# A one-core macaron layer: token-number product by GpSimd, gate and up matmuls ahead of the first tile, half a shared expert between the ranks

## The chip, the cores and the metric

The kernel runs on one core of a Trainium2 chip. The metric is the device time of one execution in microseconds, the median of several. Engines: TensorE (PE in the rows, PEld its weight load), VectorE (DVE), ScalarE (ACT), GpSimd (POOL) and SyncE (SP), which issues DMAs.

## The reference

A macaron block: half a mixture-of-experts layer, attention, half a mixture-of-experts layer again, with the same weights, each behind a layer norm without scale. B = 4 batches of 512 tokens, width 256; 16 routed experts of width 128, two per token, and a shared expert; three attention heads whose softmax runs over the queries.

```python
def ffn(x):                              # x: tokens x 256
    scores = sigmoid(x @ gate_w)
    selected = top_k(scores + expert_bias, 2)
    w = scores[selected] / (sum of the two + 1e-20)
    shared = (silu(x @ shared_gate_w) * (x @ shared_up_w)) @ shared_down_w
    routed = sum over e of comb[:, e] * ((silu(x @ g_e) * (x @ u_e)) @ down_e)
    return shared + routed

x = x + 0.5 * ffn(layernorm(x))
x = x + attention(layernorm(x))          # mean over heads @ fc_w.T + fc_b
x = x + 0.5 * ffn(layernorm(x))
```

## The kernel before

All in fp32 by three passes: an operand is split into a rounded high part (fp32r) and a low remainder, and a product is three TensorE matmuls (high by high, high by low, low by high; `three_pass`). The high part is a cast by ScalarE, the low part a subtraction by VectorE or GpSimd. So each of the 17 weight blocks (16 experts and the shared one, 128 x 768) is loaded by SP into one of six places, cast by ScalarE (`split_weight` in `act_program`), and subtracted by VectorE (blocks 0, 1, 2, 14, 15, 16) or GpSimd (the rest, in the order of their numbers). SP reloads a place when its low part is done. Below, a cast or a subtraction of this kind is called a rounding of its block, with the engine that does it.

The program has a front (norm of all tokens, router, ranks of the tokens within their experts, the list of tiles), a first FFN loop over 47 tiles of 128 gathered rows, attention with the front of the second FFN woven in, and the second FFN loop. Each engine has its own program (`pe_program`, `act_program`, `dve_program`, `pool_program`, `sp_program`), written out in order by hand; they meet at semaphores. The change lies between the ranks and step 33 of the first loop.

**From ranks to the first gather.** VectorE chooses two experts per token in two halves; TensorE counts ranks by matmuls (`rank_tokens`, half of the tokens each, the second waiting for the second choice). VectorE makes each pair's place (`list_tiles`, `slots`), counts tiles (`count_experts`), and marks for each of 32 pair groups the tile (`pick_tiles`, L1601, one operation of 128 x 1536 fp16 in `pick_tile`) and the lane (`pick_lanes`, L1608, four operations). The tile marks are multiplied by the token's number (`scale_tokens`, L989, 16 ScalarE operations in place); TensorE multiplies marks and lanes (`index_tokens`, 32 small matmuls in four groups, into a part of bank 6), VectorE casts the result to `gather_at` (`indexed`, L1620), and GpSimd issues an indirect DMA for each tile (`load`, L2145). The first one also waits for GpSimd's own low parts up to block 11; blocks 12 and 13 follow between the third and the fourth.

**The first loop.** In step s TensorE transposes tile s (L438), multiplies tile s - 1 by gate and up, transposes tile s - 3's product (L718) and multiplies tile s - 4 by its down weights (banks 5 and 7 in turn); ScalarE and VectorE split each result into high and low. `between1(s)` and `mid1(s)` put other work at chosen steps.

**The shared expert** is computed densely. Batches 0 and 1 go as a whole ahead of the loop or in its steps 0 and 1 (`shared_gu`, `shared_silu`, `shared_mul`, `shared_hi`, `shared_lo`, `shared_y`, `shared_sink`); batches 2 and 3 as four pieces of 256 tokens in the loop (`piece_gu`, 12 matmuls of 256 columns; `piece_silu`, `piece_mul`, `piece_hi`, `piece_lo`; `piece_y`, 6 matmuls; `piece_sink`, which adds it to x), all in bank 6 (FRONT_BANK). `PIECE_STEPS = (3, 10, 17, 24)` are the steps of `piece_gu`, with the down product three steps later. Six `fold`s (weight products for attention, L627) share bank 6 with them, five in the steps of `FOLD_STEPS`. The routing weights (`routing_weights`) are made by VectorE right behind the index cast.

## Time and profile before

| | us |
|---|---|
| median of 3 runs | 502.56 (502.23 to 504.35) |
| the profiled execution | 501.38 |
| its span, first to last instruction | 500.1 |
| TensorE busy | 439.3 (88%) |
| VectorE busy | 341.6 (68%) |
| GpSimd busy | 277.0 (55%) |
| ScalarE busy | 270.1 (54%) |

The mean granted TensorE clock is 0.961 of 2.4 GHz. The page has sums for the whole span; the change touches some 40 us of it, so the timelines of each engine, in order of time, and tables of windows are read beside it. In a timeline a row is one instruction or several merged ones: start, duration, engine, line, what it writes and reads, count, and in brackets the idle time ahead of it and what ended it.

### The profile page before, as it was taken

The numbers are of one execution on the slowest core, as the hardware profiler recorded it, in microseconds if no ns is written. First come the engines' busy times: TensorE is split into PE (matmuls) and PEld (weight loads), VectorE is DVE, ScalarE is ACT, GpSimd is POOL, SyncE is SP. The second block draws the span as 40 slices with busy tenths as digits, with TensorE's granted clock in tenths as the row PEclk, the third lists the DMA queues.
The fourth block names the chain that finished last, engine by engine and source line by source line (L and its number), as shares of the span: only waits on it lengthen the run. The fifth ranks groups of instructions, "written<-read, shape, count | busy, mean of one in ns | idle before, by whom it ended". The sixth has DMA issues, their size and how long they took to land. (4 is left out here: it accounts for less than half of the span.)

```text
span 500.1 us, 10186 instructions
## 1 busy us (share of the span) xinstructions
PE 439.3 (88%) x2963; PEld 392.6 (78%) x2963; DVE 341.6 (68%) x1068; ACT 270.1 (54%) x728; POOL 277.0 (55%) x322
## 2 busy tenths in 40 slices
PE   1676799998889999999999999989979879999982
PEld 1345699998877889978888888978868677899962
DVE  5579676565774765367557775675685788777778
ACT  4886356665666545445444454535435654677750
POOL 5383855446753853475425746748657167366660
PEclk9987599999999999999999999999998989999995
DMA  8662256554662200021000201104001556466967
GB/s 293 251 216 83 82 180 208 183 169 145 190 155 72 76 2 1 2 63 33 24 10 22 65 22 54 58 1 145 30 23 68 161 193 224 150 196 194 306 220 252
DMA packets 44468, 60.33 MB, mean 121 GB/s; under 512 B 6080, under 2 KB 36800, under 8 KB 44416
## 3 DMA queue, kind: packets, MB, share of 16 engines
q1 hardware_dynamic: 34688, 37.11, 23.2%
q0 software_dynamic: 7584, 20.98, 13.5%
q10 hardware_dynamic: 2144, 1.60, 1.0%
q8 instruction: 27, 0.44, 0.4%
q14 instruction: 25, 0.20, 0.2%
HBM read 34.75 MB, written 24.91 MB: 119 GB/s over the span
## 5 line engine op out<-in xcount | busy, mean ns | idle before, releaser
L2185 POOL TENSOR_TENSOR e_sp<-raw,e_sp 128x512 fp32r<-128x512 f32 x48 | 62.3, 1298 | 64.7 <-ACT e_sp L1215 63.9
L432 PE MATMUL bank<-v_sp,e_sp 128*128 128x256 f32 x576 | 77.7, 285 | 2.4 <-DVE x_sb L1771 2.0
L432 PEld LDWEIGHTS bank<-v_sp,e_sp 128*128 128x128 f32 x576 | 75.0, 192 | 6.2 <-issue 2.8
L432 PE MATMUL bank<-g_sp,xT 128*128 128x512 f32 x288 | 75.9, 399 | 0.3 <-DVE g_sp L1757 0.3
L1236 ACT ACTIVATE raw<-bank,softmax_row 128x512 f32<-128x512 f32 x48 | 33.2, 692 | 54.9 <-DVE softmax_row L1934 54.5
L2145 POOL DMA_INDIRECT raw<-xn_dram,gather_at x47 | 45.6, 970 | 31.1 <-PE bank L438 24.9
L2110 POOL DMA_INDIRECT pair_dram<-raw,slot_i x47 | 46.0, 980 | 26.7 <-ACT raw L1101 23.4
L432 PEld LDWEIGHTS bank<-g_sp,xT 128*128 128x128 f32 x288 | 52.2, 191 | 9.9 <-DVE g_sp L1757 0.7
L432 PE MATMUL bank<-w_hi,e_sp 128*128 x188 | 51.4, 297 | 0.8 <-DVE e_sp L1740 0.8
L1934 DVE TENSOR_REDUCE softmax_row<-bank 128x1 f32<-128x512 f32 x48 | 32.9, 686 | 25.0 <-PE bank L432 24.5
L1740 DVE TENSOR_TENSOR e_sp<-bank,e_sp 128x128 fp32r<-128x128 f32 x94 | 27.2, 289 | 33.1 <-ACT e_sp L1071 33.0
L432 PE MATMUL bank<-w_hi,xt_late 128*128 x188 | 46.1, 308 | 1.9 <-DVE xt_late L1744 1.2
L1950 DVE SCALAR_TENSOR_TENSOR v_sp<-bank,softmax_row,v_sp 128x256 fp32r<-128x256 f32 x48 | 23.2, 484 | 35.1 <-ACT v_sp L1246 35.1
L432 PE MATMUL bank<-b_sp,xT 128*128 128x256 f32 x288 | 44.2, 289 | 3.1 <-DVE v_sp L1950 2.8
L432 PE MATMUL bank<-w_hi,xT 128*128 x188 | 45.9, 307 | 0.7 <-DVE xT L1744 0.6
L432 PEld LDWEIGHTS bank<-b_sp,xT 128*128 128x128 f32 x288 | 37.9, 190 | 5.5 <-DVE v_sp L1950 4.9
L1089 ACT ACTIVATE raw<-bank 128x128 f32<-128x128 f32 x94 | 26.2, 279 | 25.0 <-PE bank L432 24.8
L432 PEld LDWEIGHTS bank<-w_hi,e_sp 128*128 128x128 f32 x188 | 35.8, 191 | 3.3 <-issue 2.0
L1071 ACT CAST e_sp<-bank 128x128 fp32r<-128x128 f32 x94 | 25.4, 270 | 21.0 <-PE bank L718 20.8
L432 PE MATMUL bank<-xT,a_sp 128*128 128x512 f32 x144 | 35.6, 394 | 0.5 <-DVE xT L1695 0.5
L432 PEld LDWEIGHTS bank<-w_hi,xt_late 128*128 128x128 f32 x188 | 33.0, 193 | 3.3 <-issue 2.9
L1750 DVE TENSOR_TENSOR raw<-raw,bank 128x128 f32<-128x128 f32 x94 | 27.0, 287 | 12.0 <-ACT raw L1089 8.2
(310 smaller groups left out, 1103.4 us busy)
## 6 DMA issues: line engine op xcount, KB each, us to landing
stage<-slab_dram SPq DMA_DIRECT2D x47, 136.0 KB
y_dram<-stage SPq DMA_DIRECT2D x47, 128.0 KB, 2.5
late_pair<-pair_dram SPq DMA_DIRECT2D x16, 256.0 KB, 4.4
slab_dram<-stage SPq DMA_DIRECT2D x17, 136.0 KB
stage<-in_w_pack SPq DMA_DIRECT2D x6, 384.0 KB, 5.1
stage_more<-in_w_pack SPq DMA_DIRECT2D x6, 384.0 KB, 3.5
x_sb<-in_x SPq DMA_DIRECT2D x4, 512.0 KB, 7.4
xn_dram<-xn_all SPq DMA_DIRECT2D x4, 512.0 KB, 5.0
```

The lines of the kernel that those rows point to most:

```text
L432: m = pe.matmul(dst, lhs[k][l], rhs[k][r], start=(first and k == 0 and i == 0), stop=(last and k == n - 1 and i == 2), skip_group_check=True)
L1071: act.copy(ht_rows[:, v % 2, 0], bank[HT_BANK][:, 0:P]).then_inc(s_hT_hi, 1)
L1089: act.activation(h_buf[:, g % 2, :], bank[GU_BANKS[g % 2]][:, 0:F], ACT.Silu).then_inc(s_silu, 1)
L1236: act.activation(e32[:, i, :], bank[S_BANKS[i]][:], ACT.Exp, bias=row_max[:, i, :], accum_out=row_sum[:, i, :]).then_inc(s_exp, 1)
L1740: dve.tensor_tensor(ht_rows[:, v % 2, 1], bank[HT_BANK][:, 0:P], ht_rows[:, v % 2, 0].bitcast(F32), ALU.subtract).then_inc(s_hT_lo, 1)
L1750: dve.tensor_tensor(h_buf[:, g % 2, :], h_buf[:, g % 2, :], bank[GU_BANKS[g % 2]][:, F:GU], ALU.mult).then_inc(s_act, 1)
L1934: dve.tensor_reduce(row_max[:, i, :], bank[S_BANKS[i]][:], AX, ALU.max, negate=True).then_inc(s_max, 1)
L1950: dve.scalar_tensor_tensor(out=v_sp[:, i, 1, :], in0=bank[V_BANK][:, 0:H], scalar=row_inv[:, i, :], in1=v_sp[:, i, 0, :].bitcast(F32), op0 ...
L2110: pool.indirect_dma_start(pair_dram, bass.IndirectOffsetOnAxis(ap=tile_id[:, j % (TOPK * NT):j % (TOPK * NT) + 1].bitcast(U32), axis=0), y ...
L2145: pool.indirect_dma_start(row_buf[0][:, n % ROWS, :], None, xn_dram, bass.IndirectOffsetOnAxis(ap=gather_at[:, n:n + 1], axis=0)).then_inc ...
L2185: pool.tensor_tensor(e_sp[:, i, 1, :], e32[:, i, :], e_sp[:, i, 0, :].bitcast(F32), ALU.subtract).then_inc(s_e_lo, 1)
```

## The change

- The product of tile marks and token numbers is one GpSimd operation over all 1536 columns, behind GpSimd's low part of block 11 and ahead of that of block 12, which now comes before the gathers. `index_tokens` waits for the whole of it in its first group.
- ScalarE, without the scalings, casts block 11 ahead of the second silu, and 14, 15, 12 and 13 right behind it; block 16 comes last.
- The first half (gate) of shared expert batch 0 is multiplied between the two rank groups.
- `piece_gu(0)`, in bank 7, goes ahead of `index_tokens`, `piece_gu(1)` between the down product of batch 0 and the first tile. The rest of pieces 0 and 1 follows in steps 1 to 4 and 4 to 7, pieces 2 and 3 start at steps 16 and 24. Folds 1 and 4 move from steps 15 and 32 to 13 and 33.
- Waits: the down product of tile 1 waits for piece 0's sum, as both use bank 7; `piece_silu` waits for the product ahead of it, as both use `piece_h`; the first gather waits for block 12's low part.
- On VectorE the cast of the slots and the first product of the routing weights stand behind the index cast, the rest of the weights behind the first tile's split in step 0; `shared_mul(0, 1)` moves behind the first product of the weights.

The diff; left out are two hunks that only put `PIECE_BANKS[p]` for `FRONT_BANK` in `piece_mul`, `piece_lo` and `piece_sink`.

```diff
     Y_BUFS = PAIRS
-    FOLD_STEPS = (8, 15, 22, 29, 32)
+    FOLD_STEPS = (8, 13, 22, 29, 33)
     LAST_FOLD = HEADS * 2 - 1
...
     FOLD_PLACE = (0, 1, 0, 1, 0, 0)
-    PIECE_STEPS = (3, 10, 17, 24)
+    PIECE_GUS = {16: 2, 24: 3}
+    PIECE_SILUS = {1: 0, 4: 1, 17: 2, 25: 3}
+    PIECE_TURNS = {2: 0, 5: 1, 18: 2, 26: 3}
+    PIECE_YS = {3: 0, 6: 1, 19: 2, 27: 3}
+    PIECE_SINKS = {4: 0, 7: 1, 20: 2, 28: 3}
+    FOLDS_BEFORE_PIECE = {2: 2, 3: 3}
+    PIECES_BEFORE_FOLD = (2, 2, 3, 4, 4, 4)
     PIECES = 2 * (B - EARLY_SHARED)
...
         TURNED = FRONT_BANK
+        PIECE_BANKS = (SIDE_BANK, FRONT_BANK, FRONT_BANK, FRONT_BANK)
         logits_all = bank[SIDE_BANK][:, BANK - NT * E:]
...
 
-            def shared_gu(r, b):
+            def shared_gu(r, b, halves=(0, 1)):
                 c = r * B + b
...
                     pe.wait_ge(s_xt_lo, DONE[1])
-                for half, done in ((0, s_sg), (1, s_su)):
+                for half in halves:
+                    done = (s_sg, s_su)[half]
                     if c == B and half == 1:
...
                     pe.wait_ge(s_lane, c + 1)
-                    pe.wait_ge(s_token, (c + 1) * CHUNK // TOPK)
+                    pe.wait_ge(s_token, 1)
                     for n in range(c * CHUNK, (c + 1) * CHUNK):
...
                 pe.wait_ge(s_fold_lo, n)
-                pe.wait_ge(s_ssink, 2 * EARLY_SHARED + min(n + 1, PIECES))
+                pe.wait_ge(s_ssink, 2 * EARLY_SHARED + PIECES_BEFORE_FOLD[n])
                 for e in range(KH):
...
                 if p == 0:
+                    pe.wait_ge(s_counted, 1)
+                    pe.wait_ge(s_score, 1)
+                elif p == 1:
                     pe.wait_ge(s_indexed, 1)
                 else:
-                    pe.wait_ge(s_fold_lo, p)
+                    pe.wait_ge(s_ssink, 2 * EARLY_SHARED + p)
+                    pe.wait_ge(s_fold_lo, FOLDS_BEFORE_PIECE[p])
                 for side in range(2):
...
                     rhs = [[front_x[0][b][:, part, k, at] for part in range(2)] for k in range(KH)]
-                    m = three_pass(bank[FRONT_BANK][:, side * PAIR:(side + 1) * PAIR], lhs, rhs)
+                    m = three_pass(bank[PIECE_BANKS[p]][:, side * PAIR:(side + 1) * PAIR], lhs, rhs)
                 m.then_inc(s_sg, 1)
...
                 for q in range(2):
-                    m = three_pass(bank[FRONT_BANK][:, q * H:(q + 1) * H],
+                    m = three_pass(bank[PIECE_BANKS[p]][:, q * H:(q + 1) * H],
                                    [[piece_hT[:, part, q * P:(q + 1) * P] for part in range(2)]],
...
                             else:
-                                pe.wait_ge(s_wlo_pool, splits_by(LAST_SPLIT - 2, False))
-                                pe.wait_ge(s_weights, 1)
+                                pe.wait_ge(s_wlo_pool, splits_by(LAST_SPLIT - 1, False))
+                                pe.wait_ge(s_slots, 2)
                         if r == 1 and g == 1:
...
                             pe.wait_ge(s_ssink, 2 * B + 6)
-                        if r == 0 and LAST_SPLIT - 1 <= g + 1 <= LAST_SPLIT:
-                            pe.wait_ge(s_wlo_pool, splits_by(g + 1, False))
+                        if r == 0 and g + 1 == LAST_SPLIT:
+                            pe.wait_ge(s_wlo_pool, splits_by(LAST_SPLIT, False))
                         if r == 0 and g + 1 in LATE_SPLITS.values():
...
                             pe.wait_ge(s_score, 1)
+                            pe.wait_ge(s_ssink, 2 * EARLY_SHARED + 1)
                         elif d == 0 and r == 1:
...
             rank_tokens(0, False)
+            pe.wait_ge(s_pair_lo, FRONT_PAIRS)
+            shared_gu(0, 0, (0,))
             rank_tokens(0, True)
-            shared_gu(0, 0)
+            shared_gu(0, 0, (1,))
             shared_gu(0, 1)
             pack_experts()
+            piece_gu(0)
             index_tokens(0)
             shared_y(0, 0)
+            piece_gu(1)
 
...
                     shared_y(0, 1)
-                if s in PIECE_STEPS:
-                    piece_gu(PIECE_STEPS.index(s))
-                if s - 3 in PIECE_STEPS:
-                    piece_y(PIECE_STEPS.index(s - 3))
+                if s in PIECE_GUS:
+                    piece_gu(PIECE_GUS[s])
+                if s in PIECE_YS:
+                    piece_y(PIECE_YS[s])
                 if s in FOLD_STEPS:
...
 
-            def scale_tokens(t0, t1):
-                act.wait_ge(s_picked, 1)
-                for t in range(t0, t1):
-                    flat = pick_tile[:, t].rearrange("p k n -> p (k n)")
-                    act.activation(flat, flat, ACT.Copy, scale=token_no[:, t:t + 1]).then_inc(s_token, 1)
-
             def keep_score(r):
...
                 act.wait_ge(s_sg, EARLY_SHARED + p + 1)
-                act.activation(piece_h, bank[FRONT_BANK][:, 0:PAIR], ACT.Silu).then_inc(s_ssilu, 1)
+                act.wait_ge(s_smul, EARLY_SHARED + p)
+                act.activation(piece_h, bank[PIECE_BANKS[p]][:, 0:PAIR], ACT.Silu).then_inc(s_ssilu, 1)
 
...
                 act.wait_ge(s_sy, 2 * EARLY_SHARED + p)
-                act.copy(piece_hT[:, 0], bank[FRONT_BANK][:, PAIR:2 * PAIR]).then_inc(s_shi, 1)
+                act.copy(piece_hT[:, 0], bank[PIECE_BANKS[p]][:, PAIR:2 * PAIR]).then_inc(s_shi, 1)
 
...
             shared_silu(0, 0)
-            scale_tokens(0, NT)
+            split_weight(LOADED[11])
             shared_silu(0, 1)
+            for n in LOADED[12:-1]:
+                split_weight(n)
             shared_hi(0, 0)
-            split_weight(LOADED[11])
-            for n in LOADED[12:]:
-                split_weight(n)
             shared_hi(0, 1)
+            split_weight(LOADED[-1])
 
...
             def mid1(s):
-                if s - 1 in PIECE_STEPS:
-                    piece_silu(PIECE_STEPS.index(s - 1))
-                if s - 2 in PIECE_STEPS:
-                    piece_hi(PIECE_STEPS.index(s - 2))
+                if s in PIECE_SILUS:
+                    piece_silu(PIECE_SILUS[s])
+                if s in PIECE_TURNS:
+                    piece_hi(PIECE_TURNS[s])
                 if s - 1 in FOLD_STEPS:
...
                 dve.tensor_copy(gather_at[:], index).then_inc(s_indexed, 1)
+                dve.tensor_copy(slot_i[:], slot[:]).then_inc(s_slots, 1)
 
...
                 if r == 0:
-                    dve.tensor_copy(slot_i[:], slot[:]).then_inc(s_slots, 1)
                     dve.wait_ge(s_score, 1)
+                    dve.tensor_tensor(work[:, :, t0:t1], picks[r][:, :, t0:t1],
+                                      score[:, t0:t1].unsqueeze(1).to_broadcast([P, TOPK, t1 - t0, E]),
+                                      ALU.mult).then_inc(s_slots, 1)
+                    yield
+                    dve.wait_ge(s_slots, 2)
                 elif t1 == NT:
                     dve.wait_ge(s_score, 2)
-                chained(dve.tensor_tensor(work[:, :, t0:t1], picks[r][:, :, t0:t1],
-                                          score[:, t0:t1].unsqueeze(1).to_broadcast([P, TOPK, t1 - t0, E]), ALU.mult))
+                if r == 1:
+                    chained(dve.tensor_tensor(work[:, :, t0:t1], picks[r][:, :, t0:t1],
+                                              score[:, t0:t1].unsqueeze(1).to_broadcast([P, TOPK, t1 - t0, E]), ALU.mult))
                 chained(dve.tensor_reduce(weight[:, :, t0:t1], work[:, :, t0:t1], AX, ALU.add))
...
             pick_lanes(3)
-            shared_mul(0, 1)
             shared_lo(0, 0)
             indexed(0)
-            run(routing_weights(0, 0, NT))
+            first_weights = routing_weights(0, 0, NT)
+            next(first_weights)
+            shared_mul(0, 1)
             shared_sink(0, 0)
...
             def between1(s):
+                if s == 0:
+                    run(first_weights)
                 if s == 1:
...
                     split_weight(LATE_SPLITS[s])
-                if s - 1 in PIECE_STEPS:
-                    piece_mul(PIECE_STEPS.index(s - 1))
-                if s - 2 in PIECE_STEPS:
-                    piece_lo(PIECE_STEPS.index(s - 2))
+                if s in PIECE_SILUS:
+                    piece_mul(PIECE_SILUS[s])
+                if s in PIECE_TURNS:
+                    piece_lo(PIECE_TURNS[s])
                 if s - 1 in FOLD_STEPS:
...
             def mid1(s):
-                if s - 4 in PIECE_STEPS:
-                    piece_sink(PIECE_STEPS.index(s - 4))
+                if s in PIECE_SINKS:
+                    piece_sink(PIECE_SINKS[s])
 
...
                     pool.wait_ge(s_xn_out, 16 * B)
-                    pool.wait_ge(s_wlo_pool, splits_by(LAST_SPLIT - 2, False))
+                    pool.wait_ge(s_wlo_pool, splits_by(LAST_SPLIT - 1, False))
                     pool.wait_ge(s_wlo_dve, splits_by(5, True))
...
                     if n == FIRST_ROWS:
-                        split_weight(LAST_SPLIT - 1)
                         split_weight(LAST_SPLIT)
...
                     split_weight(n)
+            pool.wait_ge(s_picked, 1)
+            flat = pick_tile[:].rearrange("p t k n -> p t (k n)")
+            pool.tensor_tensor(flat, flat, token_no[:].unsqueeze(2).to_broadcast([P, NT, TOPK * TILE_COLS]),
+                               ALU.mult).then_inc(s_token, 1)
+            split_weight(LAST_SPLIT - 1)
 
```

## Rows read from the trace of the kernel before

**Rows 1.** The page's 40 equal slices of 12.5 us, busy tenths of TensorE.
```profile
PE   1676799998889999999999999989979879999982
```

**Rows 2.** Windows: busy us and count by engine, granted clock, DMA share, GB/s.
```profile
40.00:50.00 10.00, 6.15 (x50) 4.46 (x50) 9.53 (x16) 7.26 (x21) 2.03 (x2) 0.84 0.23 79
50.00:60.00 10.00, 6.97 (x30) 5.88 (x30) 5.93 (x15) 4.05 (x8) 8.22 (x7) 0.50 0.26 79
60.00:70.00 10.00, 9.30 (x71) 8.86 (x70) 8.00 (x19) 5.03 (x19) 6.74 (x8) 0.92 0.57 168
```

**Rows 3.** Timeline of TensorE, ranks to step 3: start, us, line, operation, idle before.
```profile
35.15 0.29 PE L564 MATMUL bank<-choice,before 128*128 128x128 f16 x1 [2.33 <-DVE choice L1414]
...
49.65 0.58 PE L432 MATMUL bank<-w_hi,v_sp 128*128 128x256 f32 x1 [0.69 <-DVE v_sp L1340]
...
54.56 0.69 PE L438 MATMUL bank<-ident,raw 128*128 128x128 f32 x2 [1.98 <-DMA raw<-xn_dram,gather_at]
56.17 0.69 PE L438 MATMUL bank<-ident,raw 128*128 128x128 f32 x2 [0.93 <-DMA raw<-xn_dram,gather_at]
56.99 0.58 PE L432 MATMUL bank<-w_hi,xT 128*128 x1
...
63.26 0.38 PE L432 MATMUL bank<-w_hi,xT 128*128 x1 [0.57 <-DVE xT L1744]
```

**Rows 4.** Timeline of VectorE, tile picks to slot cast.
```profile
40.96 1.75 DVE L1601 TENSOR_TENSOR pick_tile<-tile_at,tile_sb 128x1536 f16<-128x1536 f16 x1
...
46.07 2.33 DVE L1608 TENSOR_TENSOR pick_lane<-bank,lane 128x1024 f16<-128x1024 f32 x2
...
48.93 0.67 DVE L1340 TENSOR_TENSOR v_sp<-bank,v_sp 128x512 fp32r<-128x512 f32 x1
49.52 0.18 DVE L1620 CAST gather_at<-bank 128x48 uint32<-128x48 f32 x1
49.64 1.07 DVE L1624 CAST slot_i<-slot 128x32 int32<-128x32 f32 x1
```

**Rows 5.** Timeline of VectorE, a routing-weight reduction and piece 0's three operations.
```profile
51.34 0.69 DVE L1630 TENSOR_REDUCE weight<-route 128x32 f32<-128x512 f32 x1
...
67.26 0.43 DVE L1358 TENSOR_TENSOR bank<-bank,raw 128x256 f32<-128x256 f32 x1
...
69.53 0.42 DVE L1362 TENSOR_TENSOR v_sp<-bank,v_sp 128x256 fp32r<-128x256 f32 x1
...
72.10 0.68 DVE L1370 SCALAR_TENSOR_TENSOR x_sb<-bank,x_sb 128x512 f32<-128x512 f32 x1
```

**Rows 6.** Timeline of GpSimd, low parts of blocks and gathers.
```profile
39.04 1.84 POOL L2019 TENSOR_TENSOR w_lo<-stage_more,w_hi 128x768 fp32r<-128x768 f32 x1
48.85 1.82 POOL L2019 TENSOR_TENSOR w_lo<-stage_more,w_hi 128x768 fp32r<-128x768 f32 x1 [7.97 <-ACT w_hi L938]
51.55 1.22 POOL L2145 DMA_INDIRECT raw<-xn_dram,gather_at  x1 [0.87 <-POOL w_lo L2019]
...
59.16 0.97 POOL L2145 DMA_INDIRECT raw<-xn_dram,gather_at  x1 [0.27 <-POOL w_lo L2019]
```

**Rows 7.** Timeline of ScalarE, the scalings.
```profile
42.74 4.35 ACT L989 ACTIVATE pick_tile<-pick_tile,token_no 128x96 f16<-128x96 f16 x16 [3.41 <-DVE pick_tile L1601]
```

**Rows 8.** GpSimd's groups by form: shapes, count | busy us, mean ns | idle before.
```profile
L2104 POOL TENSOR_TENSOR xT<-xT 128x1024 fp32r<-128x1024 f32 x1 | 2.4, 2379 | 0.0
```

**Rows 9.** Timeline of GpSimd in the front.
```profile
7.43 0.93 POOL L2036 TENSOR_SCALAR shift<-moments 128x4 f32<-128x4 f32 x1
...
11.55 0.23 POOL L2036 TENSOR_SCALAR shift<-moments 128x4 f32<-128x4 f32 x1
```

**Rows 10.** Timeline of TensorE, step 9 and piece 1's gate and up.
```profile
75.41 0.27 PE L718 MATMUL bank<-ident,raw 128*128 128x128 f32 x1
...
78.20 0.40 PE L432 MATMUL bank<-xT,w_hi 128*128 128x256 f32 x2
...
79.65 0.27 PE L718 MATMUL bank<-ident,raw 128*128 128x128 f32 x1
```

## What the change should do to the time

> **What bounds the kernel now.** I read the page first: from its fourth slice to its last but one TensorE is busy nine tenths or more in nearly every slice, and it dips twice ahead of that, in slices 3 to 5 [rows 1]. A change pays if it takes work out of the dense part or shortens the dip. The change works on the dip and on the nine steps behind it, so I went to the windows from 40 to 70 us [rows 2]: TensorE is busy 6.15 and 6.97 of 10 us, VectorE 9.53 of the first ten, and the granted clock is 0.50 from 50 to 60, the 1.2 GHz level, before it comes back. The timelines give the order [rows 3 to 6]. VectorE carries the routing: tile picks, lane picks, the cast of the gather's indices at 49.52. GpSimd then still has a weight rounding, 48.85 to 50.67, and sends the first gather at 51.55; it lands and TensorE turns the first tile at 54.56. Two more roundings stand ahead of the fourth gather, 59.16. TensorE waits, and works at half clock. From step 9 on (75.41) TensorE is the bound, so all that brings step 9 forward, and every matmul taken out behind it, is a gain to the end: later stages hang on the same loop. The GpSimd-paced steps past 30 start from TensorE's turns, so they move with it.
>
> **Part 1, the product of tile mark and token number.** Sixteen ScalarE scalings, 4.35 us together [rows 7], become one GpSimd operation over 1536 elements of 16 bits. No row shows 16 bits on GpSimd with two inputs. Its 32-bit rows give 1.82 us for 768 elements and 2.379 for 1024, 2.18 ns each over a base of 0.14, so 3.5 us [rows 6, 8]. Bounds: half the time per element 1.8, twice 6.9. I take 3.5: nothing in the rows says that a width changes GpSimd's loop. ScalarE's freed time moves roundings 11 to 13 and 14, 15 up; these wait for DMAs long landed or landing, and nobody queues behind them.
>
> **Part 2, a new neighbour.** As ScalarE's rounding 11 no longer stands behind the scalings, GpSimd's half of it follows at once on rounding 10, which ends at 40.88 [rows 6]: 1.82 us, to 42.70. At 40.96 VectorE starts the tile picks, 1.75 us, with both inputs in SBUF [rows 4]. The rows show that these two engines exclude each other in such pairs: the cast of the slots, SBUF to SBUF, took 1.07 us where the cast ahead of it, from PSUM, took 0.18; it began inside GpSimd's rounding and ended with it, 50.71 against 50.67 [rows 4, 6]. The other way round, a GpSimd operation that takes 0.23 us took 0.93 where a VectorE rounding ran [rows 9]. The Trainium skill (SBUF — State Buffer, Who interferes with whom) says that a VectorE operation with two SBUF inputs and a GpSimd one that reads SBUF share a port pair that the first to issue holds for its whole instruction. By that rule rounding 11, issued 0.1 us earlier, holds the picks back; the trace agrees in the cast, 1.07 us. Without that sentence the rows alone say the same, so the picks run 42.70 to 44.45, 1.74 us late. Bounds of the delay: 0 (VectorE is served between the roundings) and 1.8.
>
> **Part 3, to the first gather.** The product starts at 44.45 and ends at 47.95. Lane picks end at 48.40 [rows 4], now 50.14. The index product needs both, so the product is covered by 2.2 us of picks; if it takes over 5.7 us that cover is gone. Behind the last picks only one VectorE operation of the shared expert, 0.67 [rows 4], is left ahead of the index cast (the other one, about as long, moves behind): cast 50.81 to 50.99. Rounding 12, which the first gather now waits for as well, follows the product, 47.95 to 49.77, and is over by then, so the first gather goes out 0.3 us after the cast, at 51.3 against 51.55: 0.25 earlier only. With no hold-up it would be 49.65, 1.9 earlier. The fourth gather has one rounding ahead of it instead of two, 57.1 against 59.16.
>
> **Part 4, TensorE ahead of the first tile.** Half of shared expert 0 goes into the 2.33 us in which TensorE waits for the second ranks [rows 3]: its six matmuls of 512 columns fit at full clock and reach past by some 0.2 us at half; it keeps the engine fed, so the ranks may also run faster. I count 0 (bounds -0.3 to +0.3). Piece 0's gate and up, 1.44 us at full clock [rows 10], stand ahead of the index product. They wait for the expert count and the kept scores, both done when the tile picks start, and the index product queued behind them waits for the token product anyway: hidden. Piece 1's stand between the shared down product and the first turn. That stretch had twelve products from 49.65 to 52.58 (54.56 less the wait), at half clock, some 2.6 us without the tail of the last one, then 1.98 us of waiting for the gather [rows 3]. Starting at 50.8, down product and piece end at 53.7 at full clock, ahead of the gather's landing (51.3 + 3.0 = 54.3), or at 56.0 at half. TensorE has less to do between 42.7 and 47.9 than it had, so I take it near half: first turn at 55.7, 1.1 late. The first gate and up product came 2.43 us behind the first turn, 1.61 of it the second gather [rows 3]; that is now there, so I take 1.2: 56.9, level with 56.99 (bounds 55.1 to 58.4).
>
> **Part 5, steps 1 to 8.** From 56.99 to 75.41 were 18.42 us. TensorE loses piece 0's gate and up (1.44), and the down product of shared expert 1 runs at 1.44 instead of 2.6, as the clock is back some us earlier; it gains piece 1's down product (6 of the 12 matmuls, 0.72): 1.9 less, 2.4 with the 0.57 wait at 63.26. But VectorE stood at 8.00 of 10 us there [rows 2], and gets a second piece in these steps, 0.43 + 0.42 + 0.68 = 1.53, and the routing weights, a reduction of 0.69 and five small ones, behind the first tile [rows 5]. ScalarE's copy of piece 0 now waits for VectorE's product at the end of step 1, with the second tile's silu queued behind it; and TensorE's down product of tile 1, in step 5, waits for VectorE's sum of piece 0, whose bank it takes, with every later step queued behind. Neither wait stands in the trace of before; each is worth 0 to one such operation, 0.7. So of 1.9 to 2.4 I take 0.9 (bounds 0 to 2.4). Step 9: 75.41 - 0.1 - 0.9 = 74.4.
>
> **Part 6, behind step 9.** Piece 1 is gone from the dense loop: 1.44 + 0.72 = 2.16, in full, as TensorE is at nine tenths and over there [rows 1]. Folds at 13 and 33 cost what they cost at 15 and 32, and pieces 2 and 3 what they cost; fold 1's loads go out at step 8 as before and have four steps, over 5 us, against six. Fold 0's loads wait for the routing weights and the third turn; the latter is the later one in both kernels. SP's last weight load waits for rounding 11, which is earlier.
>
> **Sum.** 1.0 + 2.16 = 3.2 us. Profiled execution 501.38 - 3.2 = 498.2; it lies 1.18 under the median of the three runs, 502.56, so 499.4 for the median.
>
> **Rivals.** (a) VectorE is served between roundings 10 and 11, or comes before: first gather at 49.65, TensorE's first turn bound by its own queue near 54, so 1.2 of the 1.7 arrives: 498.2. For it: the picks are ready within 0.1 us of the gap, earlier if the ranks run at full clock. Against: GpSimd's roundings follow each other with no gap in the trace (the row of 39.04 has no idle time ahead of it) [rows 6]. (b) VectorE becomes the bound in steps 1 to 8 and TensorE gets nothing of part 5, or the first turn comes at 56.0 and over: step 9 at 76.4, 1.0 later than before, and only 2.16 - 1.0 = 1.2 is left, 501.4. For it: the 8.00 of 10; against: VectorE has ends of waits there that can be filled. (c) Slower: 16 bits are slow on GpSimd. The index product then starts with the product's end. At 6.9 us the first gate and up come 1.1 late, 500.6; past about 9 us the gain is gone; at 12 us the first gate and up are 6.2 late: 6.2 - 0.9 - 2.16 = 3.1 slower, 505.7. For it: no row has 16 bits; against: 12 us would be 3.5 times the time per element of the rows. (d) The change works but the later GpSimd-paced steps eat it: against it, those gathers wait on TensorE's turns; inside (b)'s chance.
>
> **How the numbers follow.** Forecast 0.42, its own range 498.6 to 500.6; (a) 0.25, (b) 0.22, (c) 0.11, of which 0.05 over 505. Half a per cent, 2.5 us, is about what a measurement of this kernel can tell from no change: below 500.05 lie (a) and three quarters of the forecast, 0.57; above 505.1 only (c)'s far part, 0.05; between, 0.38. The range runs from half a microsecond beyond (a) to (b)'s far side: 497.3 to 502.3.
>
> **What would show it.** Part 2: the tile picks last 3.5 us or start late, beside a rounding. Part 1: the product's duration. Part 3: first gather near 51.3, fourth near 57. Part 4: granted clock from 50 to 60 above 0.50 and first turn near 55.7. Part 5: step 9 at 74.4, VectorE over 8.5 of 10 us from 58 to 68. Part 6: no piece's gate and up between steps 9 and 15, and a constant lead from there to the end. It is wrong if the lead at step 9 isn't the lead at the end, or if the product outlasts the lane picks.

## The result, and the profile after

The changed kernel took 497.05 us (495.25 to 498.29) where the kernel before, beside it, took 502.69 (502.23 to 504.35): a ratio of 0.988 with an interval of 0.984 to 0.992, or 5.64 us less. The forecast was 499.4, 3.2 us less; the time lies just below the lower end of its range, 497.3. The profiled execution took 495.25 us with a span of 494.0, 6.1 less than before.

First the page of the changed kernel, TensorE's busy time and its 40 slices, which answer to [rows 1]: the dip is still there, and TensorE has 432.5 us of work instead of 439.3.

```profile
PE 432.5 (88%) x2963; PEld 386.7 (78%) x2963; DVE 340.1 (69%) x1068; ACT 265.7 (54%) x712; POOL 282.2 (57%) x323
...
PE   1585899999789999999999999989969879999972
```

The same windows as in [rows 2], with the same columns:

```profile
40.00:50.00 10.00, 4.61 (x54) 4.20 (x54) 9.89 (x17) 2.88 (x5) 9.13 (x5) 0.88 0.36 118
50.00:60.00 10.00, 7.57 (x53) 6.58 (x53) 7.92 (x19) 3.62 (x11) 8.18 (x8) 0.95 0.32 94
60.00:70.00 10.00, 9.83 (x80) 9.45 (x80) 9.01 (x26) 6.56 (x25) 6.35 (x7) 1.00 0.61 175
```

TensorE has less to do between 40 and 50, yet from 50 on it runs at a granted clock of 0.95 where [rows 2] had 0.50, and from 60 on it is busy 9.83 of 10 us. The timelines of the changed kernel tell how, each one beside its group of before. VectorE, from the tile picks on [rows 4], and a low part in the first steps:

```profile
40.78 1.87 DVE L1613 TENSOR_TENSOR pick_tile<-tile_at,tile_sb 128x1536 f16<-128x1536 f16 x1
...
48.48 0.21 DVE L1632 CAST gather_at<-bank 128x48 uint32<-128x48 f32 x1
48.60 0.23 DVE L1633 CAST slot_i<-slot 128x32 int32<-128x32 f32 x1
...
64.78 0.95 DVE L1288 TENSOR_TENSOR w_lo<-stage_more,w_hi 128x768 fp32r<-128x768 f32 x1
```

GpSimd [rows 6], with the new product in it:

```profile
39.22 5.09 POOL L2040 TENSOR_TENSOR w_lo<-stage_more,w_hi 128x768 fp32r<-128x768 f32 x2
44.27 2.75 POOL L2194 TENSOR_TENSOR pick_tile<-pick_tile,token_no 128x1536 f16<-128x1536 f16 x1
46.98 1.81 POOL L2040 TENSOR_TENSOR w_lo<-stage_more,w_hi 128x768 fp32r<-128x768 f32 x1
49.66 1.22 POOL L2166 DMA_INDIRECT raw<-xn_dram,gather_at  x1 [0.87 <-POOL w_lo L2040]
...
55.49 0.96 POOL L2166 DMA_INDIRECT raw<-xn_dram,gather_at  x1 [0.27 <-POOL w_lo L2040]
...
65.08 1.47 POOL L2166 DMA_INDIRECT raw<-xn_dram,gather_at  x1 [0.52 <-PE bank L445]
```

The first row is roundings 10 and 11 in one: 5.09 us where two take 3.6. In narrower stretches of the timeline each stands alone:

```profile
39.22 1.81 POOL L2040 TENSOR_TENSOR w_lo<-stage_more,w_hi 128x768 fp32r<-128x768 f32 x1
...
40.99 3.31 POOL L2040 TENSOR_TENSOR w_lo<-stage_more,w_hi 128x768 fp32r<-128x768 f32 x1
```

So rounding 10 takes 1.81 us, as it does undisturbed, and rounding 11 takes 3.31. The tile picks lie between the two and last 1.87 us, against 1.75 in [rows 4]: they start while rounding 10 still runs and lose 0.1 us, and it is rounding 11 that stands back, by 1.5 us. So the picks are not late; the first gather goes out at 49.66 instead of 51.55, the fourth at 55.49 instead of 59.16.

TensorE, from the second ranks to step 9 [rows 3, 10]:

```profile
35.23 0.23 PE L572 MATMUL bank<-choice,before 128*128 128x128 f16 x1 [0.88 <-DVE choice L1426]
...
47.16 1.28 PE L624 MATMUL bank<-pick_tile,pick_lane 128*128 128x48 f16 x32 [4.39 <-POOL pick_tile L2194]
48.53 0.58 PE L439 MATMUL bank<-w_hi,v_sp 128*128 128x256 f32 x1
...
51.14 0.40 PE L439 MATMUL bank<-xT,w_hi 128*128 128x256 f32 x2
...
52.70 0.44 PE L445 MATMUL bank<-ident,raw 128*128 128x128 f32 x2
54.22 0.44 PE L445 MATMUL bank<-ident,raw 128*128 128x128 f32 x2 [1.08 <-DMA raw<-xn_dram,gather_at]
55.01 0.38 PE L439 MATMUL bank<-w_hi,xT 128*128 x1 [0.34 <-issue]
...
59.81 0.38 PE L439 MATMUL bank<-w_hi,xT 128*128 x1 [1.00 <-DVE xT L1762]
...
71.48 0.27 PE L730 MATMUL bank<-ident,raw 128*128 128x128 f32 x1
```

The wait for the second ranks is 0.88 instead of 2.33, as half of shared expert 0 fills it. The index product waits 4.39 for GpSimd's product and ends at 48.44; VectorE, behind the last lane pick and one more operation, comes to the index cast at 48.48. So the two paths are level here, and neither has time to spare. Piece 1 (51.14) ends just when the first tile lands, so the first turn, 52.70, has no wait ahead of it. The first gate and up product comes at 55.01 (1.98 earlier than in [rows 3]), step 9 at 71.48 (3.93 earlier than in [rows 10]). The span is 6.1 shorter, 2.2 more than the lead at step 9: about what piece 1's 2.16 of TensorE work behind it gives.

### The profile page after: what moved, and what is told of

Its sections match the earlier page's. It is cut to its first block and busy times, and to the rows that moved or that the text cites. A ratio compares the mean times of both kernels' runs of the same rounds, so it can differ in the third digit from the quotient of the medians.

```text
span 494.0 us, 10179 instructions
## 1 busy us (share of the span) xinstructions
PE 432.5 (88%) x2963; PEld 386.7 (78%) x2963; DVE 340.1 (69%) x1068; ACT 265.7 (54%) x712; POOL 282.2 (57%) x323
```

## The experiments

The runs form three groups, each on one chip with the kernel before beside it; differences are taken within a group. In the second group the changed kernel did not run; its runs are held against the 5.3 to 5.8 us that the changed kernel gains in the other groups. The second ranks start up to 2.0 us apart from run to run (34.34 to 36.31), so the traces are compared from the second ranks on. Medians and ratios to before, then us from the second ranks to the first gather, to the first gate and up product, to step 9 and to the end:

```
                                 median  less than before, ratio [interval]   gather  gate/up  step 9     end
before                                                                        16.40    21.84   40.26  464.95
changed                          497.05  -5.64  0.988 [0.984, 0.992]          14.43    19.78   36.25  458.77
1  changed again                 495.13  -5.31  0.990 [0.987, 0.993]          14.42    19.71   36.24  458.45
1  half behind the ranks         496.06  -4.38  0.990 [0.988, 0.993]          15.99    21.05   38.64  460.87
1  pieces 0, 1 in the loop       498.70  -1.74  0.996 [0.994, 0.998]          14.50    19.81   37.58  461.57
1  product by ScalarE            495.74  -4.70  0.990 [0.987, 0.992]          15.46    20.83   37.35  460.06
2  picks delayed                 498.08  -3.91  0.993 [0.991, 0.995]          16.17    21.61   38.11  461.25
2  product twice                 499.14  -2.85  0.995 [0.993, 0.997]          17.70    22.87   40.51  463.20
2  half behind, rounding 11 late 498.10  -3.89  0.993 [0.991, 0.995]          14.81    19.96   37.17  459.29
2  late low parts                496.15  -5.84  0.989 [0.986, 0.992]          14.52    19.75   36.03  459.61
3  changed again                 495.93  -5.81  0.990 [0.987, 0.992]          14.42    19.76   36.25  458.86
3  half behind the ranks         497.73  -4.01  0.993 [0.991, 0.995]          16.09    21.66   38.14  461.23
3  half behind, rounding 11 late 496.83  -4.91  0.991 [0.988, 0.993]          14.81    19.86   37.51  460.44
3  combination                   498.16  -3.58  0.994 [0.991, 0.996]          14.35    20.09   39.05  462.35
```

Before took 500.44, 501.99 and 501.74 in the three groups. By the intervals a difference from before is good to 1.0 to 1.5 us (2.0 in the first row); up to step 9, three traces of the changed kernel agree within 0.1 us, two of each kernel with the half behind the ranks within 0.7 (0.5 at step 9). Each trace is one execution, and that of the changed kernel is the fastest of its runs all three times, 0.9 to 1.8 us under its median, so a loss read at step 9 can be larger than the loss in the medians. Of the differences from the changed kernel that follow, within a group, only that of the pieces has ratio intervals that don't overlap; the others rest on the traces. Behind step 9, kernels that are the same there differ by up to 1.5 us in what is left (422.1 to 423.6), so the lead at step 9 tells more of the front than the end does.

**The changed kernel again**, as the base of the first group and of the third:

> The changed kernel once more, on the chip of the three kernels below, so that they have a time and a trace beside them. Expected: some 5.6 us under the kernel before; granted clock 1.00 from 34 to 47 us, first gather near 49.7, first turn near 52.7, step 9 near 71.5.

> The changed kernel again, on the chip of the three runs that follow. Both theories: about 5.3 us under the kernel before (ratio near 0.9895), tile picks 1.9 us, beside a rounding of block 10 of about 5.1 us for two.

5.31 and 5.81 us less than before, with the picks at 1.85 and 1.87 us. The result repeats.

**Half of shared expert 0 behind the ranks**, in the first group and the third:

```diff
             rank_tokens(0, False)
-            pe.wait_ge(s_pair_lo, FRONT_PAIRS)
-            shared_gu(0, 0, (0,))
             rank_tokens(0, True)
-            shared_gu(0, 0, (1,))
+            shared_gu(0, 0)
```

> Only the half of shared expert batch 0 goes back behind both ranks. Theory (the half between the ranks keeps the clock up and brings VectorE to the pair of ports first): TensorE idles 2.3 us again, the granted clock falls to 0.50 near 34 us, the second ranks take some 0.3 us longer, the tile picks are ready near 41.0 instead of 40.8, behind the start of GpSimd's rounding 11, and are held to 42.8; first gather near 51.2, total 1.3 to 2.2 us over the changed kernel. Rival (the half is worth its own TensorE time and no more): the picks slip by 0.3, the first gather too, total 0.3 over.

> The half of shared expert 0 back behind the ranks. Theory (the half matters only because it brings the picks in ahead of rounding 11): picks 3.3 us, product 1.5 us late, total 0.9 to 1.5 us over the changed kernel of this call. Rival (the half costs and gives nothing in the total): within 0.3 us of it.

In the medians 0.9 and 1.8 us were lost, the first under the 1.3 to 2.2 expected, the second over the 0.9 to 1.5; by the ratios 0.3 and 1.6, and at step 9 2.4 and 1.9. VectorE's and then GpSimd's timeline of the second of these runs:

```profile
41.08 3.33 DVE L1611 TENSOR_TENSOR pick_tile<-tile_at,tile_sb 128x1536 f16<-128x1536 f16 x1
```

```profile
39.18 3.61 POOL L2038 TENSOR_TENSOR w_lo<-stage_more,w_hi 128x768 fp32r<-128x768 f32 x2
44.49 2.76 POOL L2192 TENSOR_TENSOR pick_tile<-pick_tile,token_no 128x1536 f16<-128x1536 f16 x1 [1.70 <-DVE pick_tile L1611]
...
51.36 1.22 POOL L2164 DMA_INDIRECT raw<-xn_dram,gather_at  x1 [2.35 <-DVE gather_at L1630]
```

This is the hold-up that the prediction had put into the changed kernel: the two roundings take 3.61, undisturbed, and the picks 3.33; the product waits for them, and the first gather is 1.7 us later from the ranks on. What the half changed is small: it keeps TensorE fed, and from 36 to 42 the granted clock is 1.00 instead of 0.54 to 0.73 in the four runs without it; the long product of the second ranks takes 0.43 us instead of 0.64, and the picks start 5.55 us behind the ranks' start, without the half 5.81. Rounding 11 begins 5.67 to 5.77 behind them in all of these runs. A quarter of a microsecond decides which engine asks first.

**The picks delayed**, the half left in place: three tiny VectorE operations ahead of the picks, some 0.4 us together, so that rounding 11 has begun when they start.

```diff
             count_experts()
+            for _ in range(3):
+                chained(dve.memset(hold[:], 0.0))
             pick_tiles()
```

> The changed kernel with three chained fills of one column on VectorE ahead of the tile picks, some 0.4 us. Theory (of the tile picks and rounding 11 the one that is ready first when rounding 10 ends gets the ports, the other waits to the end): the picks are now ready behind the start of rounding 11, last some 3.3 us instead of 1.85 and end 1.7 to 1.9 us later; first gather 1.3 to 1.6 us later. Rival (VectorE comes first whenever it asks at about that time): picks of 1.85 us, all 0.4 us later.

VectorE's row of the picks and GpSimd's rows beside it:

```profile
41.48 3.29 DVE L1614 TENSOR_TENSOR pick_tile<-tile_at,tile_sb 128x1536 f16<-128x1536 f16 x1
```

```profile
39.53 3.62 POOL L2043 TENSOR_TENSOR w_lo<-stage_more,w_hi 128x768 fp32r<-128x768 f32 x2
44.85 2.75 POOL L2197 TENSOR_TENSOR pick_tile<-pick_tile,token_no 128x1536 f16<-128x1536 f16 x1 [1.70 <-DVE pick_tile L1614]
```

A delay of 0.4 us makes the first gather 1.75 later (1.3 to 1.6 was expected) and step 9 1.9 later, and the gain over before falls to 3.9. Order alone, with the half and the clock of the ranks as in the changed kernel, brings the hold-up back: the lengths of the rows show it, and the gain comes close to the 3.2 that had been forecast with it. The forecast's times fit this kernel too: first gather 16.17 us behind the second ranks where it had put 51.3 (16.15), first gate and up product 21.61 where it had put 56.9 (21.75), counted from the second ranks of the kernel before.

**The half behind the ranks and rounding 11 behind the product**, so that nothing can hold the picks, in the second group and the third; beside the edit of the half:

```diff
             for n in range(NW):
-                if n not in DVE_SPLITS and n < LAST_SPLIT - 1:
+                if n not in DVE_SPLITS and n < LAST_SPLIT - 2:
                     split_weight(n)
...
                                ALU.mult).then_inc(s_token, 1)
+            split_weight(LAST_SPLIT - 2)
             split_weight(LAST_SPLIT - 1)
```

> The half of shared expert 0 behind both ranks as in e2, and GpSimd's rounding 11 moved behind the product, so that no GpSimd operation is ready when the tile picks are. Theory (what e2 lost is the wait for the ports): picks of 1.75 to 1.85 us, first gather 1.0 to 1.4 us earlier than in e2, total near 495.3, as the changed kernel. Rival (e2 lost it to TensorE's clock and order): first gather earlier, total as e2, near 496.1.

> The half back behind the ranks, and rounding 11 behind the product, so that nothing can hold the picks. Theory (port order is what the half is worth): picks 1.75 us, total back within 0.5 us of the changed kernel and 0.5 to 1.2 us under the run with the half back alone. Rival (the half is worth its six matmuls in the gap, or the clock it keeps up): total as with the half back alone, 0.9 us or more over the changed kernel.

The picks take 1.75 us again and the first gather is back to within 0.4 us of the changed kernel's. In the third group 0.9 of the 1.8 us comes back, and 0.9 stays: between the two theories, with intervals too wide to weigh them. In the second group the gain over before is 3.89, no more than with the half alone (4.38 and 4.01): there the total is as the rival said, and the theory's 495.3 missed. At step 9 the half alone had cost 2.4 and 1.9; with rounding 11 out of the way 0.9 and 1.3 remain. So the order is one part of what the half is worth, and not the whole. In the trace of the third group's run the first gate and up product is 0.1 late and step 9 1.3 late; the windows show what lies between:

```profile
50.00:54.00 4.00, 2.09 (x15) 1.65 (x14) 2.10 (x5) 1.69 (x3) 3.36 (x4) 0.96 0.29 78
54.00:58.00 4.00, 3.90 (x21) 3.50 (x21) 2.97 (x9) 0.94 (x3) 3.12 (x4) 0.61 0.20 57
```

TensorE was done early with piece 1, waited 1.26 and 0.65 us for the first two gathers, and then had a granted clock of 0.61 in its first steps, where the changed kernel has 1.00 (its rows stand with the next experiment). That the rest of the half's worth is this clock is argued, not shown; in the second group the same kernel has 1.00 there, and most of its 0.9 at step 9 is a wait of 0.61 for a gather at 65.03.

**Pieces 0 and 1 back in the loop**, at steps 3 and 10, with their bank, waits and folds as before:

```diff
-    FOLD_STEPS = (8, 13, 22, 29, 33)
+    FOLD_STEPS = (8, 15, 22, 29, 32)
...
-    PIECE_GUS = {16: 2, 24: 3}
+    PIECE_GUS = {3: 0, 10: 1, 17: 2, 24: 3}
...
-            piece_gu(0)
             index_tokens(0)
             shared_y(0, 0)
-            piece_gu(1)
```

> Only the pieces and folds go back to their steps and bank of before (pieces at 3, 10, 17, 24, folds at 8, 15, 22, 29, 32); the rest of the change stays. Theory (a matmul taken out of the dense loop is worth its time, in full): 2.16 us for piece 1 behind step 9 and 0.7 to 1.4 ahead of it, 2.9 to 3.6 us over the changed kernel. Rival (the pieces also keep TensorE's clock up ahead of the first tile): granted clock 0.50 until some us behind the first turn, 4 to 5 us over.

3.6 us lost in the medians, 3.0 by the ratios: the largest part of the change, at the upper end of the theory's range and short of the rival's. The first gather and the first gate and up product are where they are in the changed kernel (14.50 and 19.81), so the pieces cost nothing ahead of the first tile; step 9 is 1.3 later, and what follows it 1.4 to 1.8 longer than in the three traces of the changed kernel, where 2.16 was expected. Windows of this run, then two of the changed kernel's:

```profile
46.00:50.00 4.00, 3.36 (x41) 3.33 (x42) 3.76 (x8) 0.07 (x1) 3.04 (x3) 0.50 0.01 2
50.00:54.00 4.00, 1.43 (x8) 0.98 (x7) 2.57 (x5) 1.69 (x3) 3.37 (x4) 0.93 0.30 89
54.00:58.00 4.00, 3.90 (x21) 3.50 (x21) 2.67 (x9) 0.65 (x2) 3.12 (x4) 0.60 0.15 48
```

```profile
50.00:54.00 4.00, 3.14 (x21) 2.74 (x20) 2.50 (x6) 1.69 (x3) 3.36 (x4) 0.88 0.24 70
54.00:58.00 4.00, 3.43 (x27) 3.20 (x28) 3.71 (x11) 1.27 (x4) 3.12 (x3) 1.00 0.25 70
```

Without piece 1 TensorE is busy 1.43 of the four us ahead of the first gate and up product (waiting 1.55 and 1.02 for gathers), and its clock in the four behind is 0.60; the changed kernel is busy 3.14 there and then has 1.00. In this pair what fills the gap also pays behind it.

**The product by ScalarE again**, behind the early roundings:

```diff
-            for n in LOADED[12:-1]:
+            for n in LOADED[12:14]:
+                split_weight(n)
+            scale_tokens(0, NT)
+            for n in LOADED[14:-1]:
                 split_weight(n)
...
-            pool.wait_ge(s_picked, 1)
-            flat = pick_tile[:].rearrange("p t k n -> p t (k n)")
-            pool.tensor_tensor(flat, flat, ...)
             split_weight(LAST_SPLIT - 1)
```

> Only the product goes back to ScalarE, 16 scalings, put behind its roundings 14 and 15; roundings 12 and 13 follow the scalings. Theory (the product itself was worth little, it ran beside the lane picks either way): scalings end near 47, rounding 12 on GpSimd near 49.8, first gather near 50.7 instead of 49.7, total 0.5 to 1.0 us over the changed kernel. Rival (the product is the main part of the gain): 2 us and more over.

0.6 us lost in the medians, nothing by the ratios (0.9897 for both), 1.1 at step 9: 4.35 us of ScalarE instead of 2.75 of GpSimd, and ScalarE's cast for the shared expert comes behind it, for which VectorE waits 1.12 us ahead of its low part and the index cast; the first gather is 1.0 later. By its trace the move to GpSimd is worth about a microsecond at step 9; in the total it can't be told from nothing.

**The product twice**, the first time with ones:

```diff
+            pool.tensor_tensor(flat, flat, ones[:, 0:TOPK * TILE_COLS]..., ALU.mult).then_inc(s_twice, 1)
+            pool.wait_ge(s_twice, 1)
             pool.tensor_tensor(flat, flat, token_no..., ALU.mult).then_inc(s_token, 1)
```

> The changed kernel with a second GpSimd product of the same size, by ones, ahead of the product. What is measured is what a later first gather costs in the end. Expected cost of the operation 2.75 us (the 16-bit product's length). Theory (TensorE has nothing else to do there): first gather 2.8 us later, first gate and up product 2 to 2.8 later, and the same at step 9 and at the end. Rival (VectorE is the bound in steps 1 to 8 and TensorE waits for it anyway): step 9 less than 1.5 us later.

GpSimd's timeline:

```profile
43.74 3.09 POOL L2194 TENSOR_TENSOR pick_tile<-pick_tile,ones 128x1536 f16<-128x1536 f16 x1
46.91 2.75 POOL L2197 TENSOR_TENSOR pick_tile<-pick_tile,token_no 128x1536 f16<-128x1536 f16 x1
...
52.40 1.22 POOL L2166 DMA_INDIRECT raw<-xn_dram,gather_at  x1 [0.96 <-DVE gather_at L1632]
...
60.77 1.64 POOL L2166 DMA_INDIRECT raw<-xn_dram,gather_at  x1 [0.30 <-issue]
...
63.95 1.73 POOL L2166 DMA_INDIRECT raw<-xn_dram,gather_at  x1 [0.30 <-issue]
```

3.2 us more of GpSimd make the first gather 3.3 later and step 9 4.3 later. So the lane picks cover nothing of a longer product: its end and theirs are level in the changed kernel, as read above, and a delay of the first gather arrives in full at step 9. In the medians 2.5 to 3.0 us were lost, less than the 4.3 of the trace. The extra microsecond comes from two later gathers, issued while VectorE forms a low part: 1.64 and 1.73 us instead of 0.95, and TensorE then waits 1.07 for tile 5.

**VectorE's low parts of blocks 14 to 16 later**: the first in step 2, and all behind the pieces' operations, to take away the wait of 1.00 at 59.81.

```diff
-    LATE_SPLITS = {1: 14, 3: 15, 5: 16}
+    LATE_SPLITS = {2: 14, 3: 15, 5: 16}
...
-                if s in LATE_SPLITS:
-                    split_weight(LATE_SPLITS[s])
                 if s in PIECE_SILUS:
                     piece_mul(PIECE_SILUS[s])
                 if s in PIECE_TURNS:
                     piece_lo(PIECE_TURNS[s])
+                if s in LATE_SPLITS:
+                    split_weight(LATE_SPLITS[s])
```

> The changed kernel with VectorE's rounding 14 in step 2 instead of 1, and roundings 14, 15 and 16 behind the piece's operation of their step instead of ahead of it. Theory (VectorE is the bound in step 3, where TensorE waits 1.0 us for the third tile's split): that wait falls to 0.2 or less, step 9 0.5 to 0.9 us earlier, total the same. Rival (the next VectorE operation in the line takes its place): step 9 and total as they were.

The wait is gone from TensorE's timeline and a short one stands two products later:

```profile
61.57 0.30 PE L730 MATMUL bank<-ident,raw 128*128 128x128 f32 x1 [0.18 <-DVE e_sp L1758]
```

Step 9 comes 0.2 earlier, not the 0.5 to 0.9 expected, and the total, 5.84 less than before, can't be told from the changed kernel's. VectorE is busy 9.23 of the ten us from 60 on, so what it does first only changes which product waits for it.

**A combination**: the half kept, rounding 11 behind the product, rounding 12 ahead of the eighth gather instead of the first, and the late low parts, left out below with the waits that move along. (The expectation names two steps the wrong way round: VectorE's rounding 14 moves from step 1 to step 2.)

```diff
-                if n not in DVE_SPLITS and n < LAST_SPLIT - 1:
+                if n not in DVE_SPLITS and n < LAST_SPLIT - 2:
                     split_weight(n)
...
-            split_weight(LAST_SPLIT - 1)
+            split_weight(LAST_SPLIT - 2)
...
                     if n == FIRST_ROWS:
                         split_weight(LAST_SPLIT)
+                    if n == FIRST_ROWS + 4:
+                        split_weight(LAST_SPLIT - 1)
```

> The changed kernel with the half between the ranks kept, rounding 11 behind the product, rounding 12 in front of the eighth gather instead of the first, and the rounding of block 14 by VectorE in step 1 instead of step 2. Theory (the first gather's last wait is the index cast, once rounding 12 is out of its way): first gather 0.3 to 0.8 us earlier behind the second ranks than in the changed kernel, step 9 as much earlier plus up to 0.2 of the wait at step 3, total 0 to 1.0 us under it. Rival (TensorE's own queue, the pieces, sets the first turn): first turn within 0.2 us of the changed kernel's, total the same.

Both missed: it lost 2.2 us against the changed kernel. GpSimd's rows of the first gather and of rounding 12 in its new place, then VectorE's low part beside it, then TensorE's wait:

```profile
49.00 1.22 POOL L2166 DMA_INDIRECT raw<-xn_dram,gather_at  x1 [2.35 <-DVE gather_at L1632]
...
59.58 1.83 POOL L2040 TENSOR_TENSOR w_lo<-stage_more,w_hi 128x768 fp32r<-128x768 f32 x1
```

```profile
59.38 2.85 DVE L1288 TENSOR_TENSOR w_lo<-stage,w_hi 128x768 fp32r<-128x768 f32 x1
```

```profile
62.58 0.30 PE L730 MATMUL bank<-ident,raw 128*128 128x128 f32 x1 [2.09 <-DVE e_sp L1758]
```

The first gather came 0.07 earlier, not 0.3 to 0.8: behind the ranks its last wait is VectorE's index cast, 48.09 by its end, in this kernel and, within 0.1 us, in the changed one; rounding 12 was no wait of its own. And where rounding 12 went, it met a low part on VectorE: 2.85 us instead of 0.95, a wait of 2.09 for TensorE, and a first gate and up product already 0.3 late. So this kernel is slower than the changed one, and the late low parts alone are no faster than a measurement can tell.

## Why the prediction missed, point by point

**What stands ahead of the parts.** By [rows 1] TensorE's dense part begins in the sixth slice, not in the fourth; nothing in the sum hangs on it.

**Part 1, the product.** The step taken, 3.5 us from the time per element of 32 bits, was too long: 2.75, or 1.79 ns per element if there is no base, inside its bounds. Rival (c) is out. The product ends at 47.02 instead of the forecast 47.95, 0.9 us ahead of the last lane pick where 2.2 had been said. But the cover was misjudged: TensorE's 1.28 us of index products stand behind the product's end, so the two paths to the index cast are level, and 3.2 us more of product delay the first gather by 3.3.

**Part 2, the new neighbour: this step failed.** Rounding 11 did move up behind rounding 10, and the two engines do exclude each other, as read from [rows 4, 9]. But the step took the picks to be 1.74 us late because they start 0.1 us behind the gap in the trace of before, and they were not: 1.87 us against 1.75, and GpSimd gave way, 3.31 us for rounding 11. In the run with the picks delayed, where they are held as forecast, the first gather comes 1.75 later, the first gate and up product 1.8 and step 9 1.9: that is what this step got wrong in the changed kernel. Rival (a) happened, with its first gather (49.65) but not its size: the first turn came at 52.70, not near 54. Its evidence stood in the prediction, "ready within 0.1 us of the gap, earlier if the ranks run at full clock"; they did. By the Trainium skill (SBUF — State Buffer, Who interferes with whom), issue order decides who is held. The runs agree where the order is clear: picks 0.12 to 0.16 us behind the start of rounding 11 take 3.3 us, picks that start 0.17 to 0.22 ahead of it take 1.8 to 1.9. Only in the combination do the records put VectorE's low part 0.2 us ahead of GpSimd's (59.38, 59.58), and it is held all the same; but it overlaps the operation ahead of it by 0.1, so a record's start is not the moment of asking, to that precision. In both cases GpSimd was still at work when VectorE's record starts, in the combination at a gather, 58.61 to 59.56; why the order came out the other way there stays open.

**Part 3, the first gather.** It said 51.3, and 49.65 without the hold-up, 49.55 by its own terms; 49.66 was measured. That this agrees is luck, as two errors cancel: the gap between the last release and the issue is 0.87, not 0.3 (0.87 stands in [rows 6] too, and should have been taken), and VectorE reached the index cast at 48.48, 0.6 earlier than worked out. The fourth gather came at 55.49, not at 57.1.

**Part 4, TensorE ahead of the first tile.** The half between the ranks was counted at 0; it is worth 0.9 to 1.8 us in the medians, of which the order at the picks is the part that is shown. The stretch behind the index product was taken near half clock: it runs at 0.70 from 46 to 50 and at 0.88 from 50 to 54, piece 1 ends with the first tile's landing, and the first gate and up product comes at 55.01 instead of 56.9. This second miss follows from Part 2: in the run with the picks delayed the clock is 0.50 from 46 to 54, and the product comes where the forecast had put it. Of the 2.9 us by which step 9 came earlier than said, 1.9 lie up to this product.

**Part 5, steps 1 to 8: this term was mis-sized.** 18.42 us became 16.47: 1.95 less, where 0.9 was taken out of 0 to 2.4. The two windows, before and after, from the first gate and up product to step 9:

```profile
56.99:75.41 18.42, 17.71 (x122) 17.02 (x122) 11.93 (x30) 8.21 (x29) 11.81 (x12) 0.88 0.47 140
55.01:71.48 16.47, 15.29 (x115) 14.33 (x116) 13.63 (x38) 8.51 (x31) 10.20 (x11) 1.00 0.54 157
```

TensorE's busy time fell by 2.42, more than the 1.9 counted; the granted clock is 1.00 in the second window and 0.88 in the first. Its idle time rose by 0.47 (0.71 to 1.18), where the step had set aside 1.0 to 1.5 for VectorE's added work. VectorE did come to 9.01 of 10 us, as feared, and a wait of 1.00 at 59.81 took the place of the 0.57 in [rows 3]; but TensorE had its work done at a granted clock of 0.95 from 50 to 60 instead of 0.50 [rows 2]. Neither of the two waits that the change adds there shows as idle time of TensorE: besides 59.81 it has only 0.17, at 66.12, for piece 1's low part.

**Part 6, behind step 9.** 2.16 was said; the span is 6.1 shorter and step 9 3.93 earlier, which leaves 2.2. TensorE has 18 matmuls fewer there (2660 against 2678), piece 1's 12 and 6, so the mechanism is right; its size agrees as far as it can be told, as the pieces put back cost 1.4 to 1.8 there and this stretch scatters by 1.5. The lead is 5.6 us at the first matmul of attention (147.58 against 153.20) and 6.1 at the end. The sign of being wrong, a lead at step 9 that isn't the lead at the end, was badly put: it leaves out the 2.16 that this part itself adds.

**The sum.** Of 2.9 us that the profiled span beats its forecast, 1.9 are the first gate and up product, which the hold-up of Part 2 accounts for, and 1.05 the steps up to 9 (part 5). The forecast's range also begins at 497.3, though half a microsecond beyond rival (a) would be 497.7. The parts, taken away one at a time, cost 3.6 (pieces), 0.9 to 1.8 (half) and 0.6 (product) in the medians, 5.1 to 6.0 together, against 5.3 to 5.8 for the whole; by the ratios they cost 3.0, 0.3 to 1.6 and 0, 3.3 to 4.6 together. So it is not shown that the parts add up to the whole.

## What to carry to other kernels

Where two engines can't run side by side and the trace has them within a few tenths of a microsecond of each other, the order is open until everything that moves either of them is counted, here a matmul group that got faster two steps upstream; price both orders, and give the nearer one no more than an even chance. Work put into a wait of TensorE can pay again behind it, in the granted clock: read that of the stretch after the gap, not only the gap. An operation that is moved off one collision should be checked against what the other engine does where it lands.

## What the runs showed that was not expected

- GpSimd's issue of a gather is held by VectorE's low part too: 1.47 us at 65.08 in the changed kernel, beside 64.78 to 65.73, against 0.94 for its neighbours; 1.64 and 1.73 with the product doubled. A gather that starts 0.05 ahead of a low part (58.01 beside 58.06 to 59.01) takes 0.94.
- GpSimd's 16-bit product of 1536 elements takes 2.75 us with the second input one value per token, and 3.09 with a row of ones; the 32-bit low parts take 1.82 for 768.
- 0.4 us of delay on VectorE costs 1.75 us at the first gather, and the 0.26 us by which the picks come sooner behind the ranks, in the changed kernel, decide over as much.
- Piece 1's 1.44 us of matmuls ahead of the first tile delay nothing, and the granted clock from 54 to 58 is 1.00 with them and 0.60 without (though 0.61 in a run that has them and came to the wait early).
